# The rows of B for six of eight pairs of states take the way through DRAM, and the stages get another order

### What is the reference?

```python
x = x + attention_block(xn) + cell_of_six_attention_nodes(xn)        # first layer
xn = layernorm(x)
x = x + mamba_and_feed_forward(xn) + mixture_of_8_experts(xn)        # second layer

# inside mamba, L = 256 steps, D_INNER = 256 channels, D_STATE = 16 states:
dt, Bm, Cm = split(xc @ x_proj_w)
dt = softplus(dt @ dt_proj_w + dt_proj_b)
def step(h, inp):
    dt_t, B_t, C_t, x_t = inp
    dA = exp(dt_t[..., None] * A)
    h = dA * h + dt_t[..., None] * B_t[:, None, :] * x_t[..., None]
    y = sum(h * C_t[:, None, :], axis=-1)
    return (h, y)
```

### What does the change do?

The rows of B of pairs 2 to 7 leave TensorE and ScalarE. GpSimd adds the bf16 parts of B to one float32 tile of 16 x 256; SyncE writes it eight times to a DRAM scratch, and reads for each pair its two rows into all 128 partitions (16 partitions a copy), to a place that held weights of the first layer. GpSimd's `state` then takes the rows from there. Pair 0 (VectorE) and pair 1 (copied by ScalarE) are as before. The order of the stages, the banks of PSUM and the numbers of idle products (after the +) are others, over the whole kernel. The diff, with the parts that only rename left out:

```diff
+READ_PAIRS = (2, 3, 4, 5, 6, 7)
+COPIED_PAIRS = tuple(k for k in POOL_PAIRS if k not in READ_PAIRS)
+COPIES = 8
...
+        b_sb = qk_in[0:NS, :, :, :, :].rearrange("p i c s r -> p (i c s r)")[:, 0:L]
...
+        b_scr = nc.dram_tensor("b_scr", [COPIES, NS, L], F32).ap()
...
+            def b_write(b):
+                sp.wait_ge(*b_sum_done.at(b))
+                hold(sp, s_held)
+                sp.dma_start(b_scr.rearrange("c n t -> n c t"), b_sb[:, :].unsqueeze(1).to_broadcast([NS, COPIES, L])).then_inc(b_written.of(b), 16)
+
+            def b_read(b, k):
+                sp.wait_ge(*b_written.at(b))
+                i = READ_PAIRS.index(k)
+                src = bass.AP(tensor=b_scr.tensor, offset=2 * k * L, ap=[[NS * L, COPIES], [0, P // COPIES], [1, 2 * L]])
+                sp.dma_start(pack_room[:, i * 2 * L:(i + 1) * 2 * L], src).then_inc(b_row_in[i], 16)
...
-"state": lambda b, k: spread(b, "b", k)
+"state": lambda b, k: None if k in READ_PAIRS else spread(b, "b", k)      # TensorE
...
             def state(b, k):                                                    # ScalarE
-                if k in POOL_PAIRS:
-                    i = POOL_PAIRS.index(k)
+                if k in COPIED_PAIRS:
+                    i = COPIED_PAIRS.index(k)
                     ready(act, b, ("b", k))
-                    if i >= 2:
-                        act.wait_ge(*hb_pool_done.at(b, i - 2))
...
+            def b_sum(b):                                                       # GpSimd
+                pool.wait_ge(*bc_steps.at(b, 1))
+                pool.tensor_tensor(b_sb[:, :], bc3[0:NS, :], bc_rem[0:NS, :], ALU.add).then_inc(b_sum_done.of(b), 1)
+
             def skip(b):
+                pool.wait_ge(*b_sum_done.at(b))
                 pool.wait_ge(*bc_steps.at(b, 4))
...
-                pool.wait_ge(*b_copied.at(b, i))
+                if k in COPIED_PAIRS:
+                    pool.wait_ge(*b_copied.at(b, COPIED_PAIRS.index(k)))
+                else:
+                    pool.wait_ge(b_row_in[READ_PAIRS.index(k)], 16)
```

More of the change, by code:

```diff
@@ L71 @@
 ON = {
-    "sync": "late t_rows pos a_write a_stack v_read o_write o_read w_up w_down store",
+    "sync": "late t_rows pos a_write a_stack v_read o_write o_read b_write b_read w_up w_down store",
     "tensor": "warm fold_q fold_k fold_v w12 bias_ff dt_fold table prep_t q k v max rows score values post_b post_a ctx node aproj values_a gather wo_y ab_t ff_y "
@@ L78 @@
               "n0_stats n1_apply n0_apply n2_stats n2_apply conv bc soft dtx state scan mix y x2 ffn_out router rank expert expert_y total",
-    "gpsimd": "consts scaled pads arrange prep_root xn_bo end_root wo_root ab_t ff_root att n0_root n2_root n0_apply skip state add x2",
+    "gpsimd": "consts scaled pads arrange prep_root xn_bo end_root wo_root ab_t ff_root att n0_root n2_root n0_apply b_sum skip state add x2",
 }
 SCHEDULE = """
-warm prep_t prep_stats prep_apply a_stack.0 fold_k.0 a_write fold_q.0 fold_v.0 k.0 q.0 aproj max.B.0 top.B.0 top.B.1 w_down.0 top.B.2 max.B.1 v.0
@@ L85 @@
[L85 to L104, removed]
@@ L105 @@
-spread_c.4 sum.3 spread_c.5 add.5 w_down.5 w_down.6 decay.7 mix.4 mix.5 add.6 expert.14 scan.6 mix.6 sum.4 scan.7 mix.7 silu.3 spread_c.6 silu.4
-expert.15+1 spread_c.7 n0_apply sum.5 expert_y.1 sum.6 sum.7 w_down.7 silu.5 store silu.6 y add.7 expert_y.2 x2 n2_stats expert_y.3 n2_root silu.7
-n2_apply expert_y.4 h_t expert_y.5 ffn.0 ffn.1 expert_y.6 expert_y.7 ffn_out total
+prep_stats warm prep_t prep_apply fold_k.0 fold_q.0 fold_v.0 k.0 q.0 aproj top.B.0 top.B.1 prep_root a_write max.B.0 top.B.2 max.B.1 v.0 fold_k.1
@@ new lines @@
+max.B.2 top.B.3 rows.B.1 max.B.3 pads score.B.0 exp.B.0 a_stack.0 fold_k.2 scaled.0 fold_q.1 rows.B.3 exp.B.1 w_down.0 exp.B.2 exp.B.3 late.0
+score.B.1 score.B.2+1 score.B.3 xn_bo a_stack.1 out.B.0 values.B.0.0 values.B.0.1 table post_b.0 fold_q.2 scaled.1 ctx.0+2 node.0 k.1 q.1 fold_v.1
+fold_q.3 max.B.4 max.B.5 top.B.4 top.B.5 k.2 late.1 fold_q.4 top.B.6 max.B.6 scaled.2 rows.B.5 max.B.7 top.B.7 score.B.4 exp.B.4 fold_k.3 fold_k.4
+rows.B.7+1 scaled.3 exp.B.5 score.B.5 score.B.6 fold_v.2 top.A.0 exp.B.6 v.1 score.B.7 exp.B.7 max.A.0 values.B.1.0 values.B.1.1 fold_k.5 post_b.1
@@ new lines @@
+max.A.1 out.B.1 top.A.1 max.A.2 ctx.1 top.A.2 top.A.3 node.1 max.A.3 q.2 max.B.8 top.B.8 w_up.0 max.B.9 k.3 v.2 top.B.9 t_rows.0 top.B.10 max.B.10
+top.B.11 add.0 rows.B.9 arrange.0 max.B.11 t_rows.1 score.B.8 rows.A.0 t_rows.2 exp.B.8 fold_v.3 rows.B.11 score.B.9 score.B.10 exp.B.9 fold_v.4
+t_rows.3 top.A.4 fold_q.5 score.B.11 max.A.4 exp.B.10 values.B.2.0 exp.B.11 out.B.2 values.B.2.1 rows.A.1 post_b.2 score.A.0 top.A.5 top.B.12 exp.A.0
+max.A.5 ctx.2 values_a top.B.13 node.2 pos.0 exp.A.1 score.A.1 q.3 k.4 max.B.12 max.B.13 w_up.1 values.A.0.0 max.B.14 rows.B.13 v.3 out.A.0 scaled.4
@@ new lines @@
+top.B.14 max.B.15 pos.1 score.A.2 top.B.15 exp.A.2 rows.A.2 top.A.6 exp.A.3 arrange.1 post_a.0 score.A.3 wo_root w_down.1 bias_end max.A.6 fold_v.5
+rows.B.15+2 score.B.12 score.B.13 values.A.1.0 exp.B.12 exp.B.13 out.A.1 exp.B.14 score.B.14 score.B.15 exp.B.15 out.B.3 post_a.1 values.B.3.0
+values.B.3.1 top.A.7 score.A.4 pos.2 exp.A.4 max.A.7 post_b.3 score.A.5 ctx.3 rows.A.3 top.B.16 exp.A.5 node.3 v_read top.B.17 score.A.6 w_up.2
+exp.A.6 exp.A.7 score.A.7 q.4 values.A.2.0 max.B.16 out.A.2 max.B.17 values.A.3.0 post_a.2 out.A.3 post_a.3 late.2 max.B.18 max.B.19 gather rows.B.17
@@ new lines @@
+v.4 top.B.18 exp.B.16 score.B.16 pos.3 score.B.17 rows.B.19 exp.B.17 exp.B.18 scaled.5 score.B.18+2 score.B.19 exp.B.19 values.B.4.0 o_write
+values.B.4.1 out.B.4 top.B.19 o_read post_b.4+1 k.5 ctx.4+1 wo_y node.4 w12 wo_apply q.5 bias_ff dt_fold.0 max.B.20 w_up.3 top.B.20 top.B.21 b_write
+dt_fold.1 max.B.21 ab_t ff_root max.B.22 rows.B.21 max.B.23 exp.B.20 score.B.20 top.B.22 v.5 consts rows.B.23 score.B.21 att top.B.23 score.B.22 ff_y
+end_root w_down.2 score.B.23 values.B.5.0 values.B.5.1 exp.B.21 exp.B.22 post_b.5+1 exp.B.23 out.B.5 ctx.5 node.5+1 z_t+24 ff_apply expert.0+3 end_y
@@ new lines @@
+b_read.2 end_apply expert.1+3 silu.0 b_read.3 n0_root end_x inproj bcdt+2 n0_stats n1_apply conv dtend w_up.4 bc xc soft dtx b_sum expert.2 state.0
+scan.0 state.1 decay.0 expert.3+1 decay.1 expert.4+9 expert.5+5 decay.2 expert.6 scan.1 mix.0 decay.3 router mix.1 state.2 expert.7+1 scan.2 rank
+spread_c.0+1 spread_c.1 expert.8 silu.1 w_up.5 expert.9+6 silu.2 b_read.4 w_up.6 w_up.7 mix.2 spread_c.2+2 spread_c.3 skip w_down.3 scan.3 state.3
+decay.4 scan.4 w_down.4 sum.0 b_read.5 add.1 state.4 state.5 expert.10+1 add.2 add.3 b_read.6 sum.1 decay.5 state.6 expert_y.0 mix.3 mix.4 expert.11
@@ L108 @@
+state.7 add.4 w_down.5 decay.6 w_down.6 sum.2 spread_c.4 expert.12 spread_c.5 scan.5 expert.13 sum.3 mix.5 expert.14+1 add.5 spread_c.6 scan.6 mix.6
+scan.7 add.6 decay.7 mix.7 sum.4 y n0_apply expert_y.1 silu.3 spread_c.7 b_read.7 expert.15 sum.5 add.7 sum.6 sum.7 silu.4 silu.5 w_down.7 expert_y.2
+x2 n2_stats expert_y.3 store silu.6 n2_apply silu.7 expert_y.4 h_t expert_y.5 ffn.0 ffn.1 expert_y.6 expert_y.7 n2_root ffn_out total
 """.split()
 BANKS = (
-    "0120120101010120120121212120120120202012012012121210210212121021021010101203714560237102710271271027102712172172172172"
@@ L113 @@
-    "71207120712"
+    "0120120101010120120121212120120120202012012012121210210212121021021010101203714562370127012701217201727202707207012701"
+    "27012"
 )
@@ L378, in hybrid_layers @@
         bc_ready, dt_ready = sig("bc_ready", 1), sig("dt_ready", CH)
-        b_copied = sig("b_copied", len(POOL_PAIRS))
+        b_copied = sig("b_copied", len(COPIED_PAIRS))
+        b_sum_done = sig("b_sum_done", 1)
+        b_written = sig("b_written", 1, 16)
+        b_row_in = [one(f"b_row_in{k}") for k in READ_PAIRS]
         hb_pool_done = sig("hb_pool_done", len(POOL_PAIRS))
@@ L473, in ps_uses @@
                 "skip": lambda: [("ysum", y_steps, HALVES - 1)],
-                "state": lambda: [(("b", *a), *((hb_done, VECTOR_PAIRS.index(a[0]) - 1) if a[0] else (first_state, CH - 1))) if a[0] in VECTOR_PAIRS else (("b", *a), b_copied, POOL_PAIRS.index(a[0]))],
+                "state": lambda: [(("b", *a), *((hb_done, VECTOR_PAIRS.index(a[0]) - 1) if a[0] else (first_state, CH - 1))) if a[0] in VECTOR_PAIRS else (("b", *a), b_copied, COPIED_PAIRS.index(a[0]))] if a[0] not in READ_PAIRS else [],
                 "spread_c": lambda: [(("c", *a), hc_done, a[0])],
@@ L617, in _ @@
             run_stages("sync", {"late": late_loads, "a_write": a_write, "t_rows": t_rows, "pos": positions, "a_stack": a_stack, "v_read": v_read_,
-                                "o_write": o_write, "o_read": o_read_, "w_up": load_up, "w_down": load_down, "store": store})
+                                "o_write": o_write, "o_read": o_read_, "b_write": b_write, "b_read": b_read, "w_up": load_up, "w_down": load_down, "store": store})
             sp.wait_ge(*out_stored.at(NSEQ - 1))
@@ L1076, in _ @@
```

(12 more changed lines are left out.)

### What does the profiler show before the change?

How to read it: one execution, slowest core, us unless ns; L and a number is a source line. 1 busy time by engine, 2 the same in 40 slices (tenths; PEclk the granted TensorE clock), 3 DMA queues, 4 the chain that set the end, 5 groups by cost and what they waited for, 6 DMA issues and landing times.

```text
span 215.1 us, 4021 instructions; the slowest of 8 cores (212.6 to 215.1 us)
## 1 busy us (share of the span) xinstructions
PE 202.6 (94%) x1539; PEld 138.8 (65%) x1539; DVE 114.6 (53%) x212; ACT 112.9 (52%) x201; POOL 50.8 (24%) x62
## 2 busy tenths in 40 slices
PE   8999999999999999999998899798998899999993
PEld 3767477756776667565655668354765556677993
DVE  1455028446917175142802752461399999995622
ACT  2245662633264735656283317303999999993240
POOL 6720492000000000000000500611008737921400
PEclk9999999999999999999999958999999999999999
DMA  5999753257572000000071000290000001001000
GB/s 105 288 317 286 146 52 41 30 134 225 192 216 95 3 0 3 0 0 3 3 144 51 0 3 0 50 320 26 2 0 0 5 0 49 0 0 52 0 3 24
DMA packets 20931, 15.42 MB, mean 72 GB/s; under 512 B 14344, under 2 KB 17288, under 8 KB 20912
## 3 DMA queue, kind: packets, MB, share of 16 engines
q1 hardware_dynamic: 20912, 15.16, 27.2%
HBM read 13.98 MB, written 0.92 MB: 69 GB/s over the span
## 4 chain that ended last, share of the span: by engine, by line
PE 78%; DVE 7%; ACT 5%; issue 3%; POOL 3%; DMA 3%; SPq 1%; DVEq 0%; ACTq 0%; POOLq 0%
PE strips L833 11%; PE strips L799 11%; PE attn_out L847 6%; PE ps L999 5%; PE ps L1055 5%; PE ps L820 5%; ACT probs L1153 3%; PE ps L734 3%; DMA first_pack<-in_b_first 3%; PE ps L1069 3%; PE ps L745 2%; PE ps L637 2%; PE attn_out L1069 2%; DVE row_max_B L1374 2%; PE ps L871 2%
## 5 line engine op out<-in xcount | busy, mean ns | idle before, releaser
L1153 ACT ACTIVATE probs<-strips 128x1024 f32<-128x1024 f32 x32 | 31.9, 1022 | 16.6 <-PE strips L833 16.2
L1374 DVE TENSOR_REDUCE row_max_B<-strips 128x4 f32<-128x1024 f32 x24 | 28.8, 1224 | 21.8 <-PE strips L799 21.6
L833 PE MATMUL strips<-q_heads_b,k_heads_b 32*128 32x256 f32 x192 | 24.4, 410 | 0.1
L799 PE MATMUL strips<-k_heads_b,q_heads_b 32*128 32x256 f32 x192 | 21.6, 417 | 1.0 <-DVE row_max_B L1374 0.7
L1683 POOL TENSOR_TENSOR rstd_wo<-veps_wo,half_neg 128x2 f32<-128x2 f32 x1 | 0.7, 730 | 85.7 <-DVE veps_wo L1344 85.7
L833 PEld LDWEIGHTS strips<-q_heads_b,k_heads_b 32*128 32x128 f32 x192 | 16.1, 189 | 3.8 <-issue 0.6
L799 PEld LDWEIGHTS strips<-k_heads_b,q_heads_b 32*128 32x128 f32 x192 | 13.6, 191 | 5.4 <-issue 2.4
L1725 POOL TENSOR_TENSOR hb<-nt,e_k 128x1024 f32<-128x1024 f32 x5 | 11.8, 2364 | 20.4 <-DVE e_k L1503 15.9
L1374 DVE TENSOR_REDUCE row_max_A<-strips 128x4 f32<-128x1024 f32 x8 | 9.8, 1226 | 9.9 <-PE strips L799 9.5
L1237 ACT ACTIVATE strips<-wmq,side_pack 128x255 f32<-128x255 f32 x32 | 13.2, 474 | 0.0
L847 PE MATMUL attn_out<-probs,vb 128*32 128x256 f32 x192 | 12.6, 385 | 0.6 <-ACT probs L1153 0.4
(11 more groups left out here) (331 smaller groups left out, 410.6 us busy)
## 6 DMA issues: line engine op xcount, KB each, us to landing
pos<-t_scr SPq DMA_DIRECT2D x16, 192.0 KB
w_e<-in_w_e SPq DMA_DIRECT2D x8, 256.0 KB, 7.3
probs<-in_w_e SPq DMA_DIRECT2D x8, 256.0 KB, 5.8
pack_room<-in_b_pack SPq DMA_DIRECT2D x2, 640.0 KB, 10.5
hb<-in_b_pack SPq DMA_DIRECT2D x2, 640.0 KB, 13.3
work<-in_b_pack SPq DMA_DIRECT2D x1, 640.0 KB, 8.4
side_pack<-in_side SPq DMA_DIRECT2D x1, 528.0 KB
t_scr<-table_row SPq DMA_DIRECT2D x16, 32.0 KB, 3.3
```

The lines of the kernel that those rows point to most:

```text
L799: mm = pe.matmul(o[:, (2 * h + qc) * L:(2 * h + qc + 1) * L], head_of(q_heads, kind, u, h, qc * P, P), head_of(k_heads, kind, u, h, 0, L), ...
L833: mm = pe.matmul(o[:, (2 * h + kc) * L:(2 * h + kc + 1) * L], head_of(k_heads, kind, u, h, kc * P, P), head_of(q_heads, kind, u, h, 0, L), ...
L1153: act.activation(heads.rearrange("p h a b -> p (h a b)"), strip_half(b, "score", kind, u), ACT.Exp).then_inc(s_exp, 1)
L1374: dve.tensor_reduce(out=top.rearrange("p q h -> p h q"), in_=strip_half(b, "max", kind, u).rearrange("p (h q t) -> p h q t", h=UNIT, q=HAL ...
```

### How fast was the old version?

| | us |
|---|---|
| timed runs | 215.75, 222.99, 223.62 (median 222.99) |
| profiled execution, its own time | 217.02 |
| its span on the slowest core (core 0, mean clock 0.984) | 215.1 |
| spans of the other seven cores (mean clock 0.998 to 1.0) | 212.6 to 213.5 |

### What was predicted before the run?

It took VectorE, busy 29.3 of 30 us, then TensorE up to the end, to bound the changed stretch. 215.75 - 0.7 (VectorE's idle time) - 0.5 (new order) = 214.6 us; it predicted 214.8 us, range 211.5 to 221.

### What happened to the run time?

New time over old: 1.0615, so slower.

| | before | after |
|---|---|---|
| timed runs, us | 215.39, 215.75, 222.99, 223.62 | 228.56, 228.81, 229.41, 229.76 |
| median, us | 219.37 | 229.11 |
| ratio | | 1.0615 (95% interval 1.0541 to 1.069) |
| profiled execution, its own time / span of the slowest core | 217.02 / 215.1 | 228.81 / 226.7 |
| ScalarE busy / VectorE busy | 112.9 / 114.6 | 110.9 / 114.9 |

Slower by 6.1%. The same kernel, unedited, was measured twice more, on two different chips: 221.56 us (ratio 1.0258, interval 1.0183 to 1.0333) and 220.33 us (1.0218, 1.0172 to 1.0265).

A forecast was written before the change was run, and what follows sets the result against it.

The forecast's parts named there:

- the strongest way to the slower side: Mamba part: B's write and read or weights queued behind it land late; scans wait 3 us, products 2 more; 220 us.
- the sum: Whole kernel: fastest timed run 215.75 us, minus 0.7 for VectorE's idle time and 0.5 for the new order, gives 214.6 us.
- the DMA load from the stretch of the kernel before: At 170 to 190 us: DMA engines carry 13 to 14 GB/s at most, so later reads of B have room.
- the 14% for slower by over 2%: Whole kernel: chance 0.14 of slower by over 2%, beside 0.73 for within 2% and 0.13 for faster by over 2%.
- VectorE loses nothing: At 160 to 190 us: VectorE is relieved of no work; only its 0.7 us of idle time can come back.
- The copies' 3.6 us on ScalarE: At 160 to about 194 us: six of seven copies of B from PSUM removed, about 0.60 us each, 3.6 in all.
- the trip's own way for pair 2: Mamba part: B through DRAM, rows there at 166 to 170 us, scan waits 0 to 2 us, most likely hidden.
- The expected 0.5 us from the order of the first layer: Attention stages: the rest of the new order may give half a microsecond.

### Why was the prediction wrong?

The forecast was 214.8 us and no change; the kernel took 229.1 us, and 220.3 and 221.6 us when it was measured again. Of the 13.5 us over the 215.6 us of the kernel before, about 5 us came in every measurement, and about 4 us of these go back to the order in which SyncE issues its transfers (ratios of 1.022 and 1.026, against 1.006 with another order). The other 8 us came in the first measurement alone, with a clock of 0.81 whose cause stays open; no term of the forecast had it, and it is what took the time beyond the forecast's range (211.5 to 221 us), at whose upper edge the two other measurements lie.

**The main cause that comes again: the experts' weights are issued behind the write of B.** SyncE issues in order. Before, it sent eight loads of weights at 137 to 141 us; in the changed order it stands at the write of B until 156.6 us, and seven of them go out at 160.6 to 172 us, between the reads of B. With the weights put ahead of that write, and the order of all other engines kept, the changed kernel took 216.8 us, 0.6% over the kernel before, against 2.2 and 2.6% without. The forecast had read the order of SyncE's stages and named late weights as the strongest way to the slower side, with 220 us. At full clock that time came, in part by luck: TensorE's wait for weights was there (up to 3.8 us, where the forecast said 2), but the scans of pairs 2 and 3, said to wait 3 us, waited for no product, and the lower clock behind TensorE's wait wasn't in it. The step that failed is the sum, which put these loads at nothing: it took the DMA load from the stretch of the kernel before (13 to 14 GB/s from 170 us on), although the change itself moves 1.8 MB of weights into it (226 GB/s in 170 to 180 us). The way to 220 us was left to the 14% for slower by over 2%.

How the 4 us divide isn't settled. With only the first weights (the up projections) put ahead, TensorE waited for weights on no core, and the kernel still took 220.8 us (ratio 1.0212, interval 1.0108 to 1.0316). The loads of the second weights still stood among the reads of B there: GpSimd waited 1.7 to 3.4 us for the rows of pair 2, against 0.4 to 1.9 us with all weights ahead, its later products met the end of the router's ranking on three cores, and those took 216.9 to 221.2 us.

**What a late weight costs was left out of the sum.** In the profile of the kernel's third measurement, the four cores whose TensorE waited 0 to 2.08 us for weights kept their clock and took 214.0 to 214.9 us; on the four that waited 2.13 to 3.73 us the clock fell for some us (0.72 to 0.83 over 10 us), and they took 216.9 to 218.7 us. On these four the sum of pair 0 on TensorE came late, GpSimd's product of pair 4 waited for it, and the scan of pair 4 waited 1.8 us for the product. The metric is the slowest of eight cores, so one late core is enough.

**"VectorE loses nothing" was wrong.** It loses no instruction, but the trip lets GpSimd start its products without waiting for ScalarE's copies, and so at another time. With the trip alone put into the old order, with the weights that were early before still early, the kernel took 221.6 us (3.0% over). On the core looked at first, two steps of the router's ranking took 1.9 and 2.3 us in place of 0.17 us, each ending with a GpSimd product; over the router and the ranking the eight cores lost 3.8 to 5.5 us each. With one wait added, that holds GpSimd's product 4 back until the ranking is over, it took 217.5 us (0.5% over). In the kernel before, ScalarE's copy for pair 4 ended at 176.5 us, just behind the ranking (over at 176.0 us), and so had kept the two apart. The Trainium skill's page "SBUF — State Buffer", section "Who interferes with whom", says that a VectorE instruction with two SBUF inputs contends with a GpSimd instruction that reads SBUF, and that the port pair which the two share is an exclusive lock. The trace agrees: the steps with two inputs in SBUF took 1.9 to 2.3 us, the one-input reduction among them 0.29 us, and the scans, whose decay comes from PSUM, 2.28 us as ever. One operation with a single SBUF input was held as well, though: the scaling of the router's maxima, 0.27 us before, took up to 1.97 us in this run. In the changed kernel itself the router and the ranking took 0.9 to 1.7 us more than in the kernel before in one profile and 0 to 2.0 us in another; what this adds to its time wasn't measured by itself.

**The copies' 3.6 us on ScalarE brought nothing.** The forecast took six copies away from ScalarE, 3.6 us, and gave them no worth, as VectorE was busy 29.3 of 30 us. ScalarE was busy 112.9 us before and 110.9 us after, and the kernel gained nothing. This step held. So did the trip's own way for pair 2: the forecast had its rows at 166 to 170 us and 0 to 2 us of wait for its scan. At full clock GpSimd used the rows from 163.5 to 166.7 us on, and the scan began at 168.6 to 170.2 us without a wait for the product. The expected 0.5 us from the order of the first layer didn't show: that order alone gave a ratio of 1.0033 (0.9994 to 1.0071).

**The rest of the 229.1 us, some 8 us, goes with a clock of 0.81.** In the first measurement it lasted about 63 us on the cores where its end is seen, and over 70 us, to the end, on the others. Ten further executions of the same kernel took 219.7 to 222.1 us, and the two profiles among them and those of seven edited kernels have no core at it. On six cores it began 2.5 to 3.5 us ahead of the first instruction of the trip, and on two it was there from 4 us on. So neither the trip nor the late weights of the same execution start it. The Trainium skill's page "TensorE: Matmul & The Clock Gate", part 1, tells of a limit on peak current that takes a whole die to 13/16 (0.81) when three or more of its cores run dense matmuls, and holds it there while the load lasts. The level agrees with the trace's 0.81. That the load brings it by itself doesn't: in the kernel before TensorE is 94% busy on every one of the eight cores, and their mean clocks were 0.984 to 1.0; and the two cores whose spell ended came back to 1.0 at 67 us with TensorE busy 62 of the 63 us ahead of it and all 8 us behind it. Whether it holds a whole die isn't shown here: in two executions two cores kept 0.99 to 1.0 while the two others of their die were at 0.93 to 0.94, but no view shows that the cores started together. The kernel before had low clocks too: beside the second measurement two of its seven executions took 236.3 us, with all four cores of one die at 0.86 to 0.88 and the other die at 1.0, and no trace shows at which level. Whether the changed kernel raises the chance of such a spell stays open: on the chip or in the state of the first measurement it wasn't tried again, and of the kernel before's four runs there two took 223 us, with no clock recorded for them.

### What carries over to other kernels?

A transfer that waits for a late result holds back every transfer behind it in its engine's order: put all loads whose room is free ahead of it, and read the order of the issuing engine as a path of its own. Before GpSimd is relieved of a wait, look at what VectorE does in the time into which its products move: small operations with two SBUF inputs there can pay up to a whole product each (1.9 to 2.3 us in place of 0.17 us here). And price a stall of TensorE as wait plus a possible stretch at the lower clock, on the worst of the cores.

### What did the runs show of the hardware that wasn't expected?

- A VectorE operation on 128 x 16 elements that takes 0.17 us alone took 1.89 to 2.28 us beside a GpSimd product of 2.36 us; on other cores an elementwise operation of 128 x 128 elements, 0.29 us alone, took up to 2.5 us.
- The fall to 1.2 GHz behind a wait of TensorE has no sharp border in these runs: in one profile of the changed kernel a core waited 2.78 us for weights and kept 1.0 (215.8 us), another waited 2.02 us and didn't (0.83 over 10 us, 217.2 us).
- A clock of 0.81, which is neither 1.2 nor 2.4 GHz, for about 63 us and more, at different places of the cores' own spans.
- A 128 KB write to DRAM landed in 2.8 us, and a 256 KB read of it, two rows spread over 128 partitions, was in use 4.2 to 5.7 us after its issue with all weights ahead, and 4.8 to 7.0 us after it with weights mixed in (two profiles of the changed kernel).
